# Layer 0 of the first chunk on rows arranged by TensorE, and layer 0 of the second chunk one pair of tiles later

## The edit

The host passes a 0/1 array `pick`. Layer 0 of the first chunk no longer multiplies rows that came back from DRAM: TensorE picks them out of `gathered` with matmuls of 128 columns into PSUM (ten arrangements of 512 columns, four matmuls each), VectorE copies x4 from there and takes the shifted rows straight from PSUM. The loads of weights are split: six, with `pick`, are waited for first. Eight small loads of x4 are gone, and the loads of xs_lo are spread differently over two queues. Warm-up has 6 matmuls in place of 4 and starts after the first six loads. z0 of the first chunk leaves PSUM by halves, and so layer 1's first product and its matmuls run by halves. Layer 0 of the second chunk moves from between pairs 1 and 2 to between pairs 2 and 3 of stage (0, 0).

```diff
@@ -39,6 +39,8 @@
 XQR = 4
+LATE = PAIRS1 - 1
+PICKX = P + G4 * (SLO - 1)
 ROWS = 2 * F + F // 2
@@ -128,6 +130,7 @@
         w1_odd = sb("w1_odd", [P, 2, O])
+        pick_sb = direct[:].rearrange("p s n -> p (s n)")[:, 0:G4 * (PICKX + P)].rearrange("p (j m) -> p j m", j=G4)
         w1b_sb = hid[:, 1, 0, :].rearrange("p (t o) -> p t o", o=O)
@@ -151,15 +154,20 @@
         s_ps = z0b_ps[:, 0, :]
-        loads = [(w0_sb[:], w0a), (w0b_sb, w0b), (w16_sb[:], w16), (signs[:], signs_in),
-                 (bias_sb[:], bias_cin), (w1_sb[:], w1[:, 0, :, :]), (w1b_sb, w1[:, 1, :, :]),
+        loads0 = [(pick_sb, pick), (w0_sb[:], w0a), (w0b_sb, w0b), (signs[:], signs_in), (w16_sb[:], w16),
+                  (bias_sb[:], bias_cin)]
+        loads = [(w1_sb[:], w1[:, 0, :, :]), (w1b_sb, w1[:, 1, :, :]),
                  (w1_odd[:], w1[:, 1, 2 * ODD:2 * ODD + 2, :]), (w2_sb[:], w2), (b2_sb[:], b2),
...
         NLOADS = len(loads)
+        s_w0 = sem("first_w_loaded")
         s_w = sem("w_loaded")
+        s_picked = sem("first_rows_picked")
+        s_first_z0 = sem("first_half_z0_ready")
+        s_half_hid = sem("first_half_hid_ready")
         s_ids = sem("ids_loaded")
@@ -224,12 +233,12 @@
             if isinstance(g, int) and KC * g + r < 2:
-                return i + (PAIRS0 + PAIRS1 // 2 if r else 0)
+                return i + (PAIRS0 + LATE if r else 0)
             return PAIRS * (KC * g + r - 1) + PAIRS0 + i
         def pairs1(g, r, i):
-            if isinstance(g, int) and KC * g + r == 0 and i < PAIRS1 // 2:
+            if isinstance(g, int) and KC * g + r == 0 and i < LATE:
                 return PAIRS0 + i
@@ -301,12 +310,6 @@
             return scratch[bass.ds(c, 1), :, :].rearrange("a m n -> (a m) n")
-        def first_x4(eng, h, loaded):
-            for q in range(G4):
-                at = (F - G4 * q) % F
-                eng.dma_start(x4[q:P:G4, 0, HC * h:HC * h + HC], halved[h, at:at + F, :]).then_inc(loaded, 16)
         def first_shifted(eng, h, to, at, tiles, loaded):
@@ -338,6 +341,7 @@
                 gather(0, k, rows_sb[:, k, :])
+            wait_apart(pool, s_picked, 6)
             with pool.Fori(1, NG) as g:
@@ -428,11 +432,10 @@
             store_first(0, s_half_stored)
-            wait_apart(sp, s_half_stored, 48)
-            first_x4(sp, 0, s_half[0])
             store_first(1, s_store[0])
             wait_apart(sp, s_store[0], 48)
-            first_x4(sp, 1, s_x4[0])
+            first_lo(sp, 1, 0, s_lo_pair0[0])
+            first_lo(sp, 0, 1, s_half[1])
             first_lo(sp, 1, 1, s_lo[0])
@@ -460,6 +463,8 @@
         def _(act):
+            for dst, src in loads0:
+                act.dma_start(dst, src).then_inc(s_w0, 16)
             for dst, src in loads:
@@ -508,6 +513,25 @@
                 relu(direct[H:P, s, :], H, H).then_inc(s_z0e, 1)
+            def first_z0():
+                def relu(out, h, lo, n):
+                    return nc.scalar.activation(out, z0_ps[lo:lo + n, h, :], ACT.Relu, bias=bias_sb[lo:lo + n, 0:1])
+                for h, ready, done in ((0, s_first_z0, s_half_hid), (1, s_p16u, s_hid)):
+                    at = slice(HC * h, HC * h + HC)
+                    act.wait_ge(ready, 1)
+                    relu(hid[0:H, 0, 0, at], h, 0, H)
+                    relu(hid[H:P, 0, 0, at], h, 0, H).then_inc(done, 1)
+                z = z0_ps[:].rearrange("p h n -> p (h n)")
+                for q in range(G4):
+                    at = F * ((q + 1) % 2)
+                    last = nc.scalar.activation(hid[F * q:F * q + F, 0, 1, :], z[at:at + F, :], ACT.Relu,
+                                                bias=bias_sb[at:at + F, 0:1])
+                last.then_inc(s_hid, 1)
+                nc.scalar.activation(direct[H:P, 0, :], z[H:P, :], ACT.Relu, bias=bias_sb[H:P, 0:1]).then_inc(s_z0e, 1)
             def copy_z1(g, r):
@@ -548,11 +572,11 @@
                 if not before:
-                    round_part(0, 0, 0)
-                    round_part(0, 0, 1)
+                    for i in range(LATE):
+                        round_part(0, 0, i)
                     round_16(0, 1)
-                    round_part(0, 0, 2)
-                    copy_z0(0, 1, 3)
+                    round_part(0, 0, LATE)
+                    copy_z0(0, 1, None)
                 elif next1:
@@ -575,17 +599,16 @@
                 copy_z1(g, r)
+            act.wait_ge(s_w0, 16 * len(loads0))
+            nc.scalar.activation(y_sb[0:1, 0:1], bias_sb[0:1, 0:1], ACT.Relu).then_inc(s_table, 1)
             act.wait_ge(s_half_stored, 48)
             first_lo(act, 0, 0, s_half[0])
-            first_lo(act, 0, 1, s_half[1])
             act.wait_ge(s_store[0], 48)
-            first_lo(act, 1, 0, s_lo_pair0[0])
             first_x16(act)
             act.wait_ge(s_w, 16 * NLOADS)
-            nc.scalar.activation(y_sb[:, 0:1], bias_sb[:, 0:1], ACT.Relu).then_inc(s_table, 1)
             round_16(0, 0)
-            copy_z0(0, 0, None)
+            first_z0()
             stages(act, stage)
@@ -610,7 +633,7 @@
             dve.memset(feat_z2[:, KC * NB * (NG - 1):B], 0.0).then_inc(s_zero, 1)
-            dve.wait_ge(s_w, 16 * NLOADS)
+            dve.wait_ge(s_w0, 16 * len(loads0))
             dve.scalar_tensor_tensor(w0_sb[:, 0, :], w0b_sb[:, 0, :], signs[:, 5:6], w0_sb[:, 0, :],
@@ -642,7 +665,7 @@
                 s = r % 2
-                dve.wait_ge(s_x4[s], 64 * ((KC // 2) * g + r // 2 + 1))
+                dve.wait_ge(s_x4[s], 64 * ((KC // 2) * g + r // 2 + s))
                 first = isinstance(g, int) and g == 0
@@ -659,24 +682,24 @@
             def first_layer0():
-                def product(h, i):
+                def half(h):
                     at = slice(HC * h, HC * h + HC)
-                    return dve.tensor_tensor(prod[:, i, :, at], x4[:, 0, at].unsqueeze(1).broadcast_to([P, 2, HC]),
-                                             xs_lo[:, 0, 2 * i:2 * i + 2, at], ALU.mult)
-                dve.wait_ge(s_half[0], 32 * G4)
-                product(0, 0).then_inc(s_half_prod, 1)
-                dve.wait_ge(s_half[1], 16 * G4)
-                product(0, 1).then_inc(s_half_prod, 1)
+                    dve.wait_ge(s_picked, 3 * h + 1)
+                    dve.tensor_copy(x4[:, 0, at], z0b_ps[:, h, :]).then_inc(s_first_x4, 1)
+                    dve.wait_ge(s_first_x4, h + 1)
+                    for i, rows in enumerate((z1_ps, q_ps)):
+                        dve.wait_ge(s_picked, 3 * h + i + 2)
+                        dve.tensor_tensor(prod[:, i, :, at], x4[:, 0, at].unsqueeze(1).broadcast_to([P, 2, HC]), rows[:],
+                                          ALU.mult).then_inc(s_prod if h else s_half_prod, 1)
+                half(0)
+                dve.wait_ge(s_w, 16 * NLOADS)
                 dve.tensor_copy(w1_hi[:], w1b_sb).then_inc(s_fold1, 1)
...
                 dve.tensor_tensor(w1_lo[:], w1b_sb, w1_hi[:], ALU.subtract).then_inc(s_fold1, 1)
-                dve.wait_ge(s_x4[0], 16 * G4)
-                dve.wait_ge(s_lo_pair0[0], 16 * G4)
-                product(1, 0).then_inc(s_prod, 1)
-                dve.wait_ge(s_lo[0], 16 * G4)
-                product(1, 1).then_inc(s_prod, 1)
+                half(1)
                 dve.wait_ge(s_half_x16, 32)
@@ -701,7 +724,8 @@
                     first = isinstance(g, int) and c == 0
-                    dve.wait_ge(s_hid, 1 if first else 2 * c + 2)
+                    if not first:
+                        dve.wait_ge(s_hid, 2 * c + 2)
                 if i == PAIRS1 // 2:
@@ -717,12 +741,22 @@
                 if isinstance(g, int) and c == 0 and i == 0:
-                    pair(pairs1(g, r, i), ring1(g, r, i), hid[:, s, 0, :], xs)
+                    dve.wait_ge(s_used, PAIRS0 - RING + 1)
+                    for h, ready, rows, done in ((0, s_half_hid, s_half[0], s_half_prod), (1, s_hid, s_lo_pair0[0], s_prod)):
+                        at = slice(HC * h, HC * h + HC)
+                        dve.wait_ge(ready, 1)
+                        dve.wait_ge(rows, 16 * G4)
+                        dve.tensor_tensor(prod[:, PAIRS0 % RING, :, at], hid[:, 0, 0, at].unsqueeze(1).broadcast_to([P, 2, HC]),
+                                          xs_lo[:, 0, 0:2, at], ALU.mult).then_inc(done, 1)
                     dve.wait_ge(s_hid, 2)
+                if isinstance(g, int) and c == 0 and i == 1:
+                    dve.wait_ge(s_half[1], 16 * G4)
+                    dve.wait_ge(s_lo[0], 16 * G4)
                 dve.tensor_tensor(raw[:, i % RAWS, :, :], hid[:, s, 1, :].unsqueeze(1).broadcast_to([P, 2, C]),
...
                 before, next1 = after(g, r)
-                if i == (0 if before else PAIRS1 // 2) and next1:
+                if i == (0 if before else LATE) and next1:
                     parts_16(g, r + 1)
@@ -786,7 +820,7 @@
                 for i in range(PAIRS1):
-                    if not before and i == PAIRS1 // 2:
+                    if not before and i == LATE:
```

(83 more changed lines are left out.)

## What the kernel has to compute

```python
e = stack([tbl_f[ids[:, f]] for f in range(32)], axis=1)      # 512 x 32 x 32
h = e
for W, b in ((W0, b0), (W1, b1), (W2, b2)):                   # W0: 128 x 32*32, W1: 128 x 64*32, W2: 1 x 64*32
    z = einsum('bhd,bmd,ohm->bod', h, e, W.reshape(O, H, F))
    z = relu(z + b[None, :, None])
    h, direct = z[:, :64], z[:, 64:]                          # the last layer: all direct
    directs.append(direct)
y = tower(concatenate([concatenate(directs, 1).sum(-1), dense_ctx], 1))   # 145 -> 512 -> 256 -> 1
```

## Baseline

| | |
|---|---|
| median of the runs | 603.23 us |
| the profiled execution / its span | 604.58 us / 602.8 us |
| busy: PE, DVE, ACT, POOL | 573.5 us (95%), 523.3 (87%), 280.1 (46%), 231.3 (38%) |
| mean granted TensorE clock | 0.981 of full speed |
| PE busy from 0 to 52.6 us, by stretches | 0 of 14.5, 6.14 of 6.30, 3.94 of 6.20, 0 of 3.50, 7.17 of 7.50, 0 of 4.40, 5.52 of 5.60, 3.59 of 4.60 |
| PE busy from 52.6 to 590 us | 536.9 of 537.4 |
| DMA from 0 to 14.5 us | 231 GB/s |
| one product of VectorE, 128x2048 (128x1024) | 2.28 us (1.23) |
| one ReLU of ScalarE, 64x1024 | 1.11 us |

### Its profile

One profiled execution on the slowest core, in us unless ns is written; L12 is line 12 of the kernel. 1 busy time (PEld: TensorE's weight loads), 2 busy tenths in 40 slices (PEclk: granted clock), 3 DMA queues, 4 the chain that ended last, 5 costly groups with the idle time before them and its releaser, 6 DMA issues.

```text
span 602.8 us, 5946 instructions
## 1 busy us (share of the span) xinstructions
PE 573.5 (95%) x1784; PEld 308.7 (51%) x1784; DVE 523.3 (87%) x302; ACT 280.1 (46%) x244; POOL 231.3 (38%) x135
## 2 busy tenths in 40 slices
PE   0669999999999999999999999999999999999998
PEld 0224555555554645555555546455555546455457
DVE  0439999999999999999999999999999899999520
ACT  0052656363737264462737263653627372733321
POOL 5775888867867363462807172000000000000000
PEclk9969999999999999999999999999999999999996
DMA  7785836555372817365564718274645627021000
GB/s 223 206 265 184 285 110 224 170 207 182 127 264 69 275 53 246 138 224 162 186 200 127 259 40 270 81 237 138 217 161 180 199 83 270 5 85 55 1 0 0
DMA packets 32672, 96.60 MB, mean 160 GB/s; under 512 B 9521, under 2 KB 19441, under 8 KB 28689
## 3 DMA queue, kind: packets, MB, share of 16 engines
q1 hardware_dynamic: 24624, 89.22, 44.4%
q10 hardware_dynamic: 3936, 5.10, 2.8%
q0 software_dynamic: 4096, 2.11, 2.2%
HBM read 91.15 MB, written 5.24 MB: 160 GB/s over the span
## 4 chain that ended last, share of the span: by engine, by line
PE 88%; DVE 3%; issue 3%; ACT 2%; DMA 2%; ACTq 1%; POOL 0%; SPq 0%; DVEq 0%
PE z_ps L809 49%; PE z_ps L818 31%; DVE prod L638 1%; PE z_ps L859 1%; PE z_ps L957 1%; PE z0b_ps L809 1%; ACT hid L492 1%; PE z_ps L848 1%; PE q_ps L885 1%; ACTq L314 1%; DVE raw L722 1%; DMA gathered<-in_table,rows_sb 1%; PE z0b_ps L967 1%; DMA xs_lo<-x_fields_first 1%; POOL gathered L333 0%
## 5 line engine op out<-in xcount | busy, mean ns | idle before, releaser
L809 PE MATMUL z_ps<-prod,w_sb 128*128 128x512 f32 x736 | 331.7, 597 | 6.1 <-DVE prod L638 5.8
L333 POOL DMA_INDIRECT gathered<-in_table,rows_now x96 | 192.9, 2009 | 104.1 <-DMA x_fields<-gathered 75.2
L809 PEld LDWEIGHTS z_ps<-prod,w_sb 128*128 128x128 f32 x736 | 139.1, 191 | 156.6 <-issue 146.4
L478 ACT ACTIVATE part_hi<-raw 128x512 fp32r<-128x512 f32 (+1 forms) x64 | 101.9, 1592 | 74.7 <-DVE raw L722 74.2
L745 DVE TENSOR_TENSOR part_lo<-raw,part_hi 128x512 fp32r<-128x512 f32 (+1 forms) x64 | 120.8, 1887 | 13.0 <-ACT part_hi L478 12.5
L492 ACT ACTIVATE hid<-z_ps,bias_sb 32x1024 f32<-32x1024 f32 (+1 forms) x90 | 99.6, 1107 | 58.7 <-PE z_ps L848 43.0
L818 PE MATMUL z_ps<-part_hi,w_hi 128*128 128x512 f32 x208 | 88.5, 501 | 0.0
L638 DVE TENSOR_TENSOR prod<-hid,xs_lo 128x2048 f32<-128x2048 f32 x32 | 73.1, 2285 | 4.1 <-ACT hid L492 4.1
L722 DVE TENSOR_TENSOR raw<-hid,xs_lo 128x2048 f32<-128x2048 f32 x32 | 73.1, 2284 | 2.1 <-ACT hid L492 2.1
L722 DVE TENSOR_TENSOR raw<-hid,xs_hi 128x2048 f32<-128x2048 f32 x32 | 73.2, 2287 | 0.0
L638 DVE TENSOR_TENSOR prod<-hid,xs_hi 128x2048 f32<-128x2048 f32 x32 | 73.1, 2284 | 0.0
(11 more groups left out here) (74 smaller groups left out, 221.1 us busy)
## 6 DMA issues: line engine op xcount, KB each, us to landing
xs_hi<-x_fields SPq DMA_DIRECT2D x60, 512.0 KB, 5.9
xs_lo<-x_fields SPq DMA_DIRECT2D x56, 512.0 KB, 6.1
x<-x_fields SPq DMA_DIRECT2D x60, 128.0 KB
x<-x_fields SPq DMA_DIRECT2D x30, 256.0 KB, 7.2
x_fields<-gathered SPq DMA_DIRECT2D x30, 128.0 KB, 6.0
xs_hi<-x_fields_first SPq DMA_DIRECT2D x8, 256.0 KB, 5.6
xs_lo<-x_fields SPq DMA_DIRECT2D x8, 256.0 KB, 4.6
xq<-x_fields SPq DMA_DIRECT2D x60, 32.0 KB, 5.4
```

What stands on the lines that cost most here:

```text
L333: pool.indirect_dma_start(out=gathered[:, k, i, :], out_offset=None, in_=table, in_offset=bass.IndirectOffsetOnAxis(ap=rows[:, i:i + 1], a ...
L478: nc.scalar.activation(flat(part_hi, i % SRING, i), flat(raw, i % RAWS, i), ACT.Copy).then_inc(s_part_hi, 1)
L809: last = pe.matmul(out[:, half, :], weights[j], prod[:, at, j, HC * half:HC * half + HC], start=start and j == 0, stop=stop and j == 1)
```

## Forecast, written ahead of the run

TensorE, unpaused from 52.62 us, was taken to bound the kernel, so layer 1's second-pair start counts. z0 0.6 us earlier, halves 1.0 gained, late layer 0 losing 0.6: 1.0 us less, predicting 602.2 us, range 598.5 to 607.

## Measured

New time over old: 0.9945, so faster.

The changed kernel took 600.75 us (median of 20 runs, 598.88 to 603.35), the kernel before 603.86 us (20 runs, 602.28 to 605.75). The ratio is 0.9945, 95% interval 0.9929 to 0.9961: 3.3 us faster, give or take 1.0. The times of the changed kernel lie in two groups, nine from 598.88 to 599.34 and nine from 601.86 to 603.35, with two between. The profiled execution is of the first group (599.16 us, span 596.9), while the one of before (604.58) lies above its median, so the two spans differ by 5.9 us, more than the kernels do. (A time also holds something outside the traced span: 1.8 us in this execution of before, 2.3 in that of the changed kernel.)

The account below looks back on a forecast made before the run.

Parts of the forecast that it names:

- What bounds the kernel: From 52.62 us TensorE works without a pause, so the change counts by when layer 1's second pair starts.
- the price of a pick: In layer 0 of the first chunk, 0.16 us per picking record of 128 columns, 12.8 us for 80.
- When picking starts: In the prologue, first six loads there by about 7.5 us, twelve warm-up records 7.7, picking from about 15.2.
- From the last pick to z0: First chunk: VectorE's product to parts 3.4 us, TensorE's rest matmuls and pair 2.2; from 31.4 to 37.1.
- Emptying z0 of the first chunk by halves: Before layer 1's first product, the first two ReLUs end 1.0 us sooner after z0.
- The late place: Second chunk's layer 0 behind pair 2 uncovers VectorE (6.84 us a pair, TensorE 6.2): 0.6 us lost once.
- The other side: Clock drops while TensorE picks: z0 some 10 us later, kernel some 612 us; slower by over 0.5%: 0.2.
- The chances: Whole kernel: faster by over 0.5% 0.3, within 0.5% 0.5, slower by over 0.5% 0.2.

## Review

### Why the prediction held in range and missed in size

- **What bounds the kernel: right.** Before, TensorE is busy for 536.9 of the 537.4 us from the start of layer 1's second pair to 590 us, and the change acts on that start. It moved from 52.62 to 46.39 us, 6.2 us earlier (5.4 of it because z0 of the first chunk came at 32.35 and not at 37.71); 1.6 was forecast for it.
- **The cause of the gain: TensorE arranges the first chunk's rows itself, so layer 0 no longer waits for the round trip through DRAM.** With the picking undone (and with it the early start of warm-up, which ended there 2.0 us before the first product was ready and so held nothing up) the kernel took 609.3 us, 1.0086 of the kernel before where the changed one is 0.9945, and z0 came at 40.0 us. With every pick issued twice it took 610.1 us, and the second pair started 9.0 us later for 80 added records, beside 1.1 of a longer warm-up: the picks stand on the path one for one. In the kernel before, filling TensorE's pause in front of the second half of layer 0, which kept it at the full rate there, gave 603.1 us, 0.9995 of before: the clock is not it.
- **The step that failed: the price of a pick.** I took 0.16 us a record of 128 columns, from tower records of 64 columns at 0.157 that I called bound by the weight load. Measured were 0.112, so 80 records took 8.9 us in place of 12.8: 3.9 us, most of the 4.6 by which the start was misjudged. The weight loads of the picks are of the same size (128x128 fp32) and do not hold them to 0.157, so that reading was wrong; what holds the tower's short records was not tried. The Trainium skill ("TensorE: Matmul & The Clock Gate", section "Wait — 56ns, not 53.3ns?") gives 55.6 ns from start to start for a matmul of 128 columns at the full clock; an fp32 record here took 0.112 us, twice that, and one of 512 columns 0.43, twice its 215.7 ns.
- **When picking starts: forecast 1.3 us too late.** The first six loads were there at 6.85 us (7.5 forecast), and the slow part of warm-up was four records long (over by 10.43), where the old one's first 5 us were slow; picking started at 13.86, not 15.2.
- **From the last pick to z0: right.** VectorE, ScalarE and TensorE take 5.9 us (26.40 to 32.34); 5.7 was forecast. Emptying z0 of the first chunk by halves gave 0.85 us more (`raw`, layer 1's first split product, starts 5.9 us after z0, before 6.8); 1.0 was forecast. From `raw` to the second pair 8.1 us, as before.
- **The late place: mis-sized, a step left out.** Moving the second chunk's layer 0 behind one more pair of layer 1 was to cost 0.6 us, from VectorE alone. It costs 2.1: from the second pair to the tower's second layer TensorE takes 528.86 us in both traces with the old place and rows in time, and 530.92 to 530.96 in all four with the late place, even where picking is undone and the second pair starts at 54.07. I had not followed ScalarE, which now empties z0 of the second chunk and z1 of the first in a row (nine copies and ReLUs of 1.11 us) and holds TensorE up for 1.55 us. VectorE's part was smaller than forecast: its instructions of 2.28 us start 2.20 apart, so a pair needs 6.6 us and not 6.84. But the old place would not have been free either. With it put back the stretch took 529.79 us, 0.9 more than before: the rows of the second chunk, for whose coming the forecast had no term, are late for the earlier start (VectorE waits 0.76 us for them, and 0.79 just before with no releaser named); the kernel took 599.6 us against 599.2, by the times no difference.
- **What is left, and what the traces add.** Of the 6.2 us 2.1 are gone by the tower, so 4.1 are left, and they agree with the measured ratio (2.4 to 4.3 us). The spans differ by 5.9. The other 1.8 is the clock at the very end: the tower's last part, the same work, took 21.3 us before (mean granted clock 0.77) and 19.6 after (0.84). Nothing shows it to be a merit of the change, for with picking kept it also took 20.4 and 21.2 us in other runs.
- **The other side: the clock did not fall among the picks.** The granted clock was 1.00 from 13.86 to 26.40 us, and the records of 512 columns between the picks took 0.43 us, where the slow ones take 0.85. The tower's 64-column records were no guide to that either.
- **The chances** gave 0.5 to a change within 0.5% and 0.3 to faster by over 0.5%, and 0.55% faster is what was measured, its interval on both sides of that bound. That the time lay in the range was in part luck: the misses of a pick's price and its start (5 us together) were partly taken back by the late place and by the half of the executions that are 3 us slower.

What stays open is why the changed kernel falls into two groups, 599.2 and 602.1 us. Both profiles are of the first. The tower's last part differed by up to 2.7 us between traces and is a candidate, but no trace of the second group tests it, and the mean granted clock speaks against it as the whole cause: 0.87 against 0.75 over some 20 us would lower the mean of the execution by about 0.005 (an estimate from these rows), and most of the second group lie 0.001 to 0.002 lower. Open is also why the ids and the first gathered rows come later in the kernel with picking undone than before (14.46 us against 11.99 for the first half).

### What to carry to other kernels

Where the first tile of a pipeline waits for a reordering through DRAM while TensorE idles, TensorE can do the reordering with 0/1 matmuls; count the picks at the rate of their columns from start to start, and check the rate against a row that streams at least as many columns. When work is moved within a stage, follow the engine that empties PSUM as well as those that fill it: two banks that become full at about the same time make one long copy chain. And before a gain is read from two traces, compare a stretch of equal work in both: here 1.8 of 5.9 us came from the clock in the last 20, while the 530 us in the middle repeated to within 0.04.

### What the runs showed of the hardware

The same last work of the tower, from the first matmul of its second layer to the end, took 21.3 us in the kernel before, 21.7 in it with its pause filled, 19.6 and 19.1 in two executions of the changed one, 20.4 with every pick issued twice, 21.2 with the late place undone and 21.7 with picking undone. The records with few columns show it, here of the changed kernel and then of the one with the late place undone (timeline of TensorE):

```profile
588.88 1.45 PE L1043 MATMUL z0b_ps<-wt_sb,hid 128*128 128x1 f32 x12
590.20 3.22 PE L1033 MATMUL z_ps<-x,wt_sb 128*128 128x64 f32 x16
```

```profile
588.04 2.64 PE L1043 MATMUL z0b_ps<-wt_sb,hid 128*128 128x1 f32 x12
590.54 3.65 PE L1033 MATMUL z_ps<-x,wt_sb 128*128 128x64 f32 x16
```

Twelve records of one column take 1.45 us before the clock falls (granted 1.00 from 588.88 to 590.20) and 2.64 after it (0.50 from 588.04 to 590.54). At the start the slow part of warm-up varied likewise: the same twelve records took 7.17, 7.36, 7.64, 7.75 and 8.38 us in five executions. The Trainium skill ("TensorE: Matmul & The Clock Gate", "What's actually happening") says that the window over which the gate judges activity is free-running and does not start with the kernel, so that the point of transition varies; by that rule spreads are to be expected at both ends, and the traces agree that the point varies. It varies by more here than the 500 ns either way that the section gives: the shortest and the longest warm-up differ by 1.2 us. Between these points the clock is full and the traces repeat: from the second pair of layer 1 to the tower's second layer, 528.86 us twice without the late place, and 530.92 to 530.96 in four traces with it. So two traces of such a kernel can differ by 1 to 3 us for their ends alone, and by hardly anything in between.
